# A decoder layer on one core: the last attention iteration interleaved with the first cross batches, the first two batches ordered anew, and the result copy moved ahead on ScalarE

## What was changed

The last iteration (b = 7) is taken out of the loop on every engine, and its steps are mixed with the cross batches 0 and 1. For this, batch 0 has PSUM banks of its own, the buffer of the even batches' terms moves from pT to kk, the wrap copies and the cross sums wait and run by halves, and the GpSimd work that stood there (qm's memset, wide_low(0), wide_low(1)) moves behind. At the start, the order of the first two batches is new on all engines, with the dummy matmuls (keep_warm) taken out of the iterations. On ScalarE, values_out(b) goes ahead of high_queries, norm_cols and norm_high.

```diff
-        z = [over(pT[:, :, :, :, :], 0, [P, KC, TK, H, HD]),
+        z = [over(kk[:, :, :, :, :], 0, [P, KC, TK, H, HD]),
-        res2 = at("res2", "kT", 960, [P, 2, D])
+        res2 = at("res2", "vext", 0, [P, 2, D])
-        x2T = at("x2T", "av", 96, [P, 2, KC, P])
+        x2T = over(pT[:, :, :, :, :], 512, [P, 2, KC, P])
+        def x1T_bank(b):
+            return b % 2 if b else 4
+        def query_bank(b):
+            return 2 + b % 2 if b else 5
...
             # GpSimd
-            for b in range(B):
+            for b in range(B - 1):
+                if b == 0:
+                    pool.wait_ge(s["var1_ready"], 2)
+                    nc.gpsimd.tensor_tensor(rstd1[:, 2:4], var1[:, 2:4], power[:, 2:4], ALU.pow
...
-            wrap_products(B - 1)
-            nc.gpsimd.memset(qm[:, :], 0.0).then_inc(s["route_queries_zeroed"], 1)
...
-            for b in range(2):
-                for c in range(KC):
-                    pair_terms(b, c)
-                if b == 0:
-                    wide_low(0)
-            attn_rstd(B - 1)
-            wide_low(1)
+            wrap_products(B - 2)
+            x_bias(B - 1)
+            wrap_products(B - 1, (0,))
+            pair_terms(0, 0)
+            wrap_products(B - 1, (1,))
+            attn_rstd(B - 2)
+            select(B - 1, 0)
+            select(B - 1, 1)
+            pair_terms(0, 1)
+            select(B - 1, 2)
+            select(B - 1, 3)
+            pair_terms(1, 0)
+            pair_terms(1, 1)
             for b in range(B):
                 pool.wait_ge(s["var3_ready"], b + 1)
                 nc.gpsimd.tensor_tensor(rstd3[:, :], var3[:, :], power[:, 0:1], ALU.pow).then_inc(s["rstd3_ready"], 1)
+                if b == 1:
+                    attn_rstd(B - 1)
                 if b + 2 < B:
                     pair_terms(b + 2, 0)
...
+                if b == 0:
+                    wide_low(0)
+                    wide_low(1)
+                    pool.wait_ge(s["x_bias_ready"], B)
+                    pool.wait_ge(s["xhat_ready"], B)
+                    nc.gpsimd.memset(qm[:, :], 0.0).then_inc(s["route_queries_zeroed"], 1)
                 if b < B - 1:
                     wide_low(b + 2)
...
             # ScalarE
+            conv_out(0, 0)
+            k_cols(1)
+            max_rows(0)
+            rounded_keys(1)
+            conv_out(0, 1)
+            rounded_queries(1)
+            probs(0, 0)
+            probs(0, 1)
+            conv_out(1, 0)
+            probs(0, 2)
+            probs(0, 3)
+            high_keys(1)
+            high_queries(1)
+            norm_cols(2)
+            values_out(0)
+            conv_out(1, 1)
+            norm_high(2)
+            for b in range(1, B - 1):
...
                 conv_out(2 * b + 1, 1)
-                if b + 1 < B:
-                    high_cols(b + 1)
+                high_keys(b + 1)
+                values_out(b)
+                high_queries(b + 1)
                 if b + 2 < B:
                     norm_cols(b + 2)
                     norm_high(b + 2)
-                values_out(b)
...
             # VectorE
+            dve.wait_ge(s["loaded_ctx0"], 16)
+            kv_products(0)
             dve.wait_ge(s["loaded_cols"], 16)
             q_cols(0)
+            skip_weights(0)
             v_rows(0)
...
-                    variances(2, B)
+                    variances(2, 4)
...
+            for r in range(RG):
+                row_max(B - 1, r)
+            attn_norm(B - 2)
+            cross_products(0, 0)
+            attn_res(B - 2)
+            cross_products(0, 1)
+            attn_out(B - 2)
+            cross_products(1, 0)
+            cross_products(1, 1)
+            cross_res(0)
+            cross_products(2, 0)
             attn_norm(B - 1)
-            for c in range(KC):
-                cross_products(0, c)
-            for c in range(KC):
-                cross_products(1, c)
+            cross_out(0)
+            cross_products(2, 1)
+            cross_res(1)
             attn_res(B - 1)
+            cross_products(3, 0)
+            cross_out(1)
             attn_out(B - 1)
-            for b in range(B):
+            cross_products(3, 1)
+            for b in range(2, B):
                 cross_res(b)
...
             # TensorE
+            scores(0)
+            x_transpose(1)
+            conv(0, 0)
+            project_keys(1)
+            project_queries(1)
+            max_transpose(0)
+            conv(0, 1)
+            scores_t(0)
+            conv(1, 0)
+            project_values(1)
+            values(0, 0)
+            values(0, 1)
+            scores(1)
+            x_transpose(2)
+            values(0, 2)
+            values(0, 3)
+            conv(1, 1)
...
             def x2_transpose(b):
                 pe.wait_ge(s["x2_ready"], b + 1)
-                if b >= 1:
+                if b == 0:
+                    pe.wait_ge(s["residual2_ready"], B)
+                else:
                     pe.wait_ge(s["x2T_ready"], 2 * b)
...
-            pe.wait_ge(s["exp_ready"], RG * B)
+            conv(2 * B - 2, 0)
             cross_queries(0)
+            values_transpose(B - 2)
+            conv(2 * B - 2, 1)
+            max_transpose(B - 1)
+            out_project(B - 2)
+            conv(2 * B - 1, 0)
+            out_project2(B - 2)
+            conv(2 * B - 1, 1)
+            scores_t(B - 1)
+            cross_sum(0, 0)
+            values(B - 1, 0)
+            values(B - 1, 1)
             cross_queries(1)
+            cross_sum(0, 1)
+            values(B - 1, 2)
+            values(B - 1, 3)
+            cross_queries(2)
+            cross_sum(1, 0)
             values_transpose(B - 1)
+            cross_sum(1, 1)
             out_project(B - 1)
+            cross_queries(3)
             out_project2(B - 1)
```

More of the change, by code:

```diff
@@ L417, in attn_rstd, with wrap_products @@
                 nc.gpsimd.tensor_tensor(rstd2[:, :], var2[:, :], power[:, 0:1], ALU.pow).then_inc(s["rstd2_ready"], 1)
-            def wrap_products(b):
-                pool.wait_ge(s["Y_ready"], 2 * KC * (b + 1))
-                for c in range(KC):
+            def wrap_products(b, chunks=range(KC)):
+                for c in chunks:
+                    pool.wait_ge(s["Y_ready"], 2 * KC * b + KC + c + 1)
                     yv = Y[:, c, 2 * b:2 * b + 2, :, 1:1 + WR, :].rearrange("p h b d i -> p (h b) d i")
@@ L429, in _, with select, x_bias @@
             low(wv_lo[:, :, :], w_sb["v"][:, :, :], wv_hi[:, :, :], (s["wv_hi_ready"], 1), "wv_lo_ready")
-            for b in range(B):
-                if FIRST_SPLIT <= b + 1 < B:
-                    norm_low(b + 1)
-                for r in range(RG):
[L435 to L439, removed]
+            def select(b, r):
+                pool.wait_ge(s["exp_ready"], RG * b + r + 1)
+                nc.gpsimd.affine_select(out=pT[:, r, :, :, :].rearrange("p t e q -> p (t e) q"),
+                                        in_=pT[:, r, :, :, :].rearrange("p t e q -> p (t e) q"),
+                                        compare_op=ALU.is_ge, fill=0.0, base=0, pattern=[[0, KC * 2], [1, P]],
+                                        channel_multiplier=-1).then_inc(s["probs_ready"], 1)
+            def x_bias(b):
+                nc.gpsimd.tensor_tensor(xb_sb[:, b, :], x_sb[:, b, :], bo_row[:, :], ALU.add
+                                        ).then_inc(s["x_bias_ready"], 1)
+            for b in range(B - 1):
+                if FIRST_SPLIT <= b + 1:
+                    norm_low(b + 1)
+                if b == 0:
+                    pool.wait_ge(s["var1_ready"], 2)
+                    nc.gpsimd.tensor_tensor(rstd1[:, 2:4], var1[:, 2:4], power[:, 2:4], ALU.pow
+                                            ).then_inc(s["rstd1_ready"], 1)
+                if b == 2:
+                    pool.wait_ge(s["var1_ready"], 3)
+                    nc.gpsimd.tensor_tensor(rstd1[:, 4:B], var1[:, 4:B], power[:, 4:B], ALU.pow
+                                            ).then_inc(s["rstd1_ready"], 1)
+                for r in range(RG):
+                    select(b, r)
                 if b >= 1:
@@ L614, in _ @@
             k_cols(0)
-            rounded_cols(0)
-            high_cols(0)
+            rounded_keys(0)
+            rounded_queries(0)
+            high_keys(0)
+            high_queries(0)
             norm_cols(1)
@@ L619, in _ @@
             nc.scalar.copy(wv_hi[:, :, :], w_sb["v"][:, :, :]).then_inc(s["wv_hi_ready"], 1)
[L620 to L624 removed]
+            conv_out(0, 0)
[16 more added lines that the diff above has]
+            for b in range(1, B - 1):
+                conv_out(2 * b, 0)
+                k_cols(b + 1)
                 max_rows(b)
[L626 to L629, removed]
+                conv_out(2 * b, 1)
+                act.wait_ge(s["avT_in_psum"], b)
+                nc.scalar.copy(avT[:, :, :], avT_ps).then_inc(s["avT_ready"], 1)
                 probs(b, 0)
                 probs(b, 1)
[L632 to L633 removed]
```

(145 more changed lines are left out.)

31 lines of the change are left out of this document (15 added, 16 removed).

## The computation

```python
x = layernorm(x + attn(x))        # 16 heads of 16, causal, pre-normalised input
x = layernorm(x + cross(ctx, ctx, x))
x = layernorm(x + ffn(x))         # 8 of 512 experts by product keys, plus a gated MLP of 1024

def cross(k, v, q):               # 16 heads of 8 rows, L = 256
    kv  = einsum('bhil,bhjl->bijhl', k, v)
    y   = irfft(rfft(kv, 2 * L) * rfft(ssm_kernel, 2 * L))[..., :L]     # a causal convolution along L
    out = y + kv * D
    return einsum('bijhl,bhil->bjhl', out, q)
```

## Where the time went without the edit

| what | value |
| --- | --- |
| time, median of 3 | 265.7 us |
| the profiled execution: its time, its span | 264.16 us, 262.4 us |
| busy: PE, PEld, DVE, ACT, POOL | 234.7, 192.5, 190.8, 125.5, 141.4 us |
| PE busy in 10:20, 20:30, 30:40 us | 7.47, 7.98, 8.91 us |
| PE busy in 40:50, 50:60, 60:70 us | 8.60, 8.59, 8.59 us |
| PE busy in 100:110, 110:120 us | 8.55, 7.44 us |
| PE busy in 120:125, 125:130, 130:135 us | 5.00, 2.85, 5.00 us |
| DVE busy in the same three | 4.23, 4.79, 3.28 us |
| granted TensorE clock in the same three | 1.00, 0.92, 0.74 |
| PE busy in 135:200 us | 65.00 us |
| POOL subtraction of 128x512 (hT_lo), mean of one | 1352 ns |
| the transposes of the head values (L1243): busy, idle before | 5.2 us, 9.6 us, of it 9.5 for ScalarE's copy (L606) |

### One profiled run, no edit

The page is one execution under the profiler, slowest core; times in us unless marked ns, Lnnn a source line. Parts: engine busy times, 40 slices in busy tenths (PEclk is TensorE's granted clock), DMA queues, the critical chain, the costliest instruction groups (busy, mean ns, idle before and its releaser), DMA issues.

```text
span 262.4 us, 5628 instructions
## 1 busy us (share of the span) xinstructions
PE 234.7 (89%) x2128; PEld 192.5 (73%) x2128; DVE 190.8 (73%) x474; ACT 125.5 (48%) x297; POOL 141.4 (54%) x208
## 2 busy tenths in 40 slices
PE   8588697979797979878699999999999999999991
PEld 2464485857676766547699998888888688999991
DVE  4287857687669675548979953899999985777644
ACT  1453657666675857466246277544385423111100
POOL 3348629394757657597568889012325664333211
PEclk9999999999999999999889999999999999999997
DMA  6994000000000003560000000000000000000001
GB/s 179 386 348 121 2 0 5 2 0 2 0 2 2 1 2 129 217 219 0 2 0 1 2 0 4 1 0 0 2 0 0 1 2 0 20 22 21 22 22 58
DMA packets 9210, 11.84 MB, mean 45 GB/s; under 512 B 864, under 2 KB 8032, under 8 KB 9184
## 3 DMA queue, kind: packets, MB, share of 16 engines
q1 hardware_dynamic: 8896, 11.21, 12.7%
q10 hardware_dynamic: 288, 0.27, 0.5%
HBM read 10.43 MB, written 1.05 MB: 44 GB/s over the span
## 4 chain that ended last, share of the span: by engine, by line
PE 71%; DVE 10%; ACT 8%; POOL 5%; issue 4%; DMA 1%; POOLq 0%; DVEq 0%; ACTq 0%
PE ps L1136 10%; PE ps L1137 10%; PE ps L1135 10%; PE ps L1270 9%; PE ps L1348 8%; PE ps L1145 6%; PE ps L1257 3%; PE ps L1220 2%; ACT xnT L558 2%; PE ps L1236 2%; PE ps L1243 1%; POOL pT L436 1%; PE ps L1368 1%; PE ps L1396 1%; PE ps L1458 1%
## 5 line engine op out<-in xcount | busy, mean ns | idle before, releaser
L436 POOL TENSOR_SCALAR_AFFINE_SELECT pT<-pT 128x512 f32<-128x512 f32 x32 | 24.1, 778 | 35.4 <-ACT pT L597 35.4
L1270 PE MATMUL ps<-kv,toep 128*128 128x288 f32 x96 | 30.0, 422 | 0.5 <-ACT Y L610 0.5
L525 POOL TENSOR_TENSOR hT_lo<-gs,hT_hi 128x512 fp32r<-128x512 f32 x9 | 12.2, 1352 | 30.1 <-ACT hT_hi L724 30.1
L610 ACT COPY Y<-ps 128x320 f32<-128x320 f32 x32 | 14.4, 448 | 25.1 <-PE ps L1270 25.1
L842 DVE TENSOR_REDUCE negmax<-ps 128x4 bf16<-128x512 f32 x32 | 19.8, 681 | 1.4 <-PE ps L1194 1.4
L597 ACT ACTIVATE pT<-ps 128x512 f32<-128x512 f32 x32 | 17.3, 599 | 5.9 <-PE ps L1220 5.9
L1270 PEld LDWEIGHTS ps<-kv,toep 128*128 128x128 f32 x96 | 16.2, 189 | 5.0 <-issue 2.1
L719 ACT ACTIVATE gs<-ps 128x512 f32<-128x512 f32 x16 | 9.6, 599 | 19.6 <-PE ps L1137 19.6
L1135 PE MATMUL ps<-down_hi,hT_lo 128*128 128x256 f32 x64 | 18.2, 284 | 0.0
L520 POOL TENSOR_TENSOR rstd<-var,power 128x1 f32<-128x1 f32 x8 | 4.4, 550 | 25.4 <-DVE var L1089 25.4
L1136 PE MATMUL ps<-down_hi,hT_hi 128*128 128x256 f32 x64 | 18.0, 282 | 0.0
(11 more groups left out here) (215 smaller groups left out, 747.8 us busy)
## 6 DMA issues: line engine op xcount, KB each, us to landing
toep<-in_L_xattn_ssm_kernel SPq DMA_DIRECT2D x4, 512.0 KB, 9.3
kk<-in_ctx SPq DMA_DIRECT2D x1, 1152.0 KB, 9.4
gate_sb<-in_L_ffn_gate_w SPq DMA_DIRECT2D x1, 1024.0 KB, 4.8
up_sb<-in_L_ffn_up_w SPq DMA_DIRECT2D x1, 1024.0 KB, 8.4
down_sb<-in_L_ffn_down_w SPq DMA_DIRECT2D x1, 1024.0 KB, 5.7
out<-y_out SPq DMA_DIRECT2D x8, 128.0 KB, 1.7
x_sb<-in_x SPq DMA_DIRECT2D x1, 768.0 KB, 10.7
deT<-in_L_ffn_down_embed SPq DMA_DIRECT2D x1, 512.0 KB, 7.9
```

The costliest lines, as they stand in the source:

```text
L436: nc.gpsimd.affine_select(out=pT[:, r, :, :, :].rearrange("p t e q -> p (t e) q"), in_=pT[:, r, :, :, :].rearrange("p t e q -> p (t e) q") ...
L525: nc.gpsimd.tensor_tensor(hT_lo[:, m, 512 * g:512 * (g + 1)], gs[:, u % 3, :], hT_hi[:, m, 512 * g:512 * (g + 1)], ALU.subtract).then_inc( ...
L610: nc.scalar.copy(Y[:, c, h, :, :, WR:YW].rearrange("p b d i -> p (b d) i"), conv_ps.rearrange("p (b i) -> p b i", i=HD)).then_inc(s["Y_rea ...
L1270: last = M(conv_ps.rearrange("p (b n) -> p b n", n=NPR)[:, :, 0:NU], toep[:, h, d * P:(d + 1) * P], kv[:, h // 2 % 2, k, h % 2, :, :, :].r ...
```

## Expected

TensorE was taken to bound the kernel where the change acts (busy 8.6 of 10 us in the attention iterations). Start 4, middle 6 and end 3.5 us sum to 13.5 us off 265.7: 252.2 us, range 248.0 to 257.5.

## Timing with the edit

Faster: a run takes 2.8% less time than it did.

The changed kernel takes 258.03 us (median of 4 runs, 257.05 to 258.63) against 265.54 us (4 runs, 264.29 to 265.86). The ratio is 0.9722, with a 95% interval of 0.9673 to 0.9771. It is faster by 7.5 us, and it misses the forecast of 252.2 us by almost 6. The two profiled executions are nearer to each other (spans 262.4 and 256.9 us, 5.5 apart): single runs of one kernel differ by 1 to 2 us, and the profile of the changed kernel is of its longest run (258.63 us), whose mean granted TensorE clock of 0.974 is the lowest of its four. Among the runs further down, one of the four of the copy alone (266.27 us) and one of the kernel before beside it (270.09 us) ran at a lower granted clock than the others (0.955 and 0.956) and stand in no ratio.

A forecast was written before the change was run, and what follows sets the result against it.

The forecast's parts named there:

- Takes four of six statistics out of the stretch ahead of the second score maximum: Start, VectorE: four statistics of about 0.55 us each leave that stretch; part of the 4 us counted on there.
- The products of the first context slice: Start: 1.55 us of products, run late at 19.29, put into VectorE's 3.30 us idle gap before q_cols(0).
- Five such waits at 1.2 us: 6 us: Middle: the head values' transpose waits 1.40 us for ScalarE's result copy; placing it ahead saves 6 us in all.
- the next candidate named: Middle: after the copy, the normalised columns for project_keys come at about 43.3, just in time; scores end at 42.2.
- can start near 110: End: interleaved, VectorE's cross products of batch 0 start near 110 instead of 116.65; 3.5 us counted on there.
- can hold cross_out(1) for 2 to 3 us: End, GpSimd: three low parts (about 1.35 us each) and a memset ahead of rstd3(1) delay cross_out(1) by 2 to 3 us.
- should only shift: Feed-forward stage, behind the attention and cross batches: it should only shift; no saving was counted there.

The follow-up runs named there:

- the copy alone: The kernel before, with only ScalarE's result copy moved ahead of qT_hi, norm_cols and norm_high from iteration 1 on: 261.46 us, ratio 0.985.

## Afterwards

### Why the prediction was right or wrong

The prediction was right in its direction and wrong in its size: 252.2 us were forecast, within 248.0 to 257.5, and 258.03 us measured. Its sum was 4 us at the start, 6 in the middle and 3.5 at the end; the middle is where it failed.

The main cause of the outcome: the change shortens the start by about 3.7 us and the last iteration with the cross batches by 3.0, and the result copy moved ahead takes 1.0 us off an iteration that nothing else holds. But VectorE's order gives back what the copy brings. The change puts 2.2 us of statistics between VectorE's last wait and the score maximum of the next batch. In every second iteration 1.7 us of skip terms stand there too, as they did before, when TensorE's wait for the copy hid them. TensorE now stands idle for both. With only these two pieces of work put into places where VectorE had waited, the changed kernel took 252.88 us (ratio 0.9556 instead of 0.9722), and the five steps in the middle took 57.7 us instead of 63.3 (before the change: 62.4).

Point by point:

- "Takes four of six statistics out of the stretch ahead of the second score maximum", 4 us at the start. Right in size: 3.7 us in the profiled run, and 3.4 us in two profiles with the same start (one with ScalarE's copy put back, one with GpSimd's memset and low parts spread out). It depends on the clock: the kernel before kept a granted clock of 1.00 there and reached iteration 1's projection at 36.52 us; with nothing changed but the copy, and a low clock at 8 to 11 us as in the changed kernel (32.83), it was at 37.91, and beside that the gain is an estimated 5.1 us. One part did not go as forecast. The products of the first context slice were to fill VectorE's idle time ahead of the queries of batch 0 (q_cols(0)), but they had to wait 2.4 us for their DMA. In the changed kernel's profile the low clock held TensorE's projection back until 11.9 us, and so they cost nothing. With the clock up, q_cols(0) started at 11.02 and 11.22 us instead of 10.29, when the projection had been done since 10.2.
- "Five such waits at 1.2 us: 6 us" in the middle. This is the step that failed, by about 7 us: 0.9 us were lost there. Of the 7, about 3.9 are the statistics (1.5 of them the clock of this execution), 2.2 are the three steps that the skip terms lengthen by 0.7 each, and 0.7 is the price of 1.2 us a wait, which was 1.0. The wait for the copy did go (5.6 us over four iterations before, none after), and the next candidate named, the normalised columns, did become the limit at 11.43 us an iteration, 1.0 us less than 12.47. What was not seen is where the statistics land: the prediction counted their leaving the first iteration and not their coming into the next one. There the step became 16.06 us, from 12.46 (14.6 in two profiles in which the clock did not fall behind it). Moved ahead into a wait of VectorE for TensorE, they let it fall to 12.15 us, and the kernel to 254.67 us.
- The same step left out a second thing: how much slack the removed wait had given to others. Before, TensorE waited 1.4 us for the copy in each iteration, and VectorE's skip terms (1.7 us in every second one) hid behind it; all steps were 12.5 us. With the copy ahead, an iteration with skip terms takes 12.1 and one without 11.4. The kernel before with nothing changed but the copy shows the same (steps of 11.4 to 11.6 and of 12.05 and 12.17 us), in all 260.9 us. With the statistics moved ahead, moving the skip terms an iteration earlier only moved the long steps (254.18 us, against 252.0 expected). Moving them ahead of VectorE's wait for the projection made every step short (11.4 to 11.8 us).
- Products of batch 0 "can start near 110" and 3.5 us at the end. Near: they start at 106.97, and 3.0 us came off. The interleaving was not undone by itself, so this is read from the traces: 55.8 us with the old order in two profiles, 52.8 with the new one.
- GpSimd's three low parts and a memset in one piece ahead of the reciprocal root of batch 1 "can hold cross_out(1) for 2 to 3 us". Right: VectorE's last step of batch 1 (cross_out(1)) waited 2.89 us, and TensorE 2.85 with it, and behind it the sum of batch 3 takes 4.43 us where later ones take 3.13. Yet the block is not the reason for the miss. With it broken up the kernel took 256.66 us, 1.4 less, and its runs overlap with those of the changed kernel. I had expected 4 us of that run: GpSimd has the same low parts to make, and TensorE waited 1.72 us a batch later instead. What was gained is mostly the clock that then did not fall.
- The feed-forward part "should only shift". Right: 107.6 and 107.9 us.

The Trainium skill, Perfetto Trace Analysis, section Optimization Strategy, says that a kernel whose busiest engine changes from stage to stage may gain from interleaving those stages. The traces agree: the stretch of the last iteration and the cross batches went from 55.81 to 52.84 us.

### What to carry to other kernels

Work that is moved has a place it leaves and a place it comes to, and both are to be priced: here the dear stretch was the one between VectorE's last wait and the next result that others needed, and the cheap one was right ahead of a wait. 2.2 us of statistics cost about 2.4 us of idle TensorE in the one (and in one execution 1.5 us of clock), and nothing in the other. Before a wait is taken away, look at what hides behind it: the saving is the distance to the next event that arrives, iteration by iteration, and not the length of the wait. And a block broken up on an engine that has the same work to do in the same time mostly moves the wait; here 1.4 us, hardly more than the noise, came of an expected 4.

### What the runs showed of the hardware

- A gap in TensorE's work costs more than its length, and not in every execution. Behind the same 2.4 us of idle time ahead of the transpose of the row maxima (2.39 and 2.40 us), the changed kernel's granted clock was 0.70 from 44 to 48 us and the next four convolution products took 1.62 us; in the kernel with GpSimd's memset and low parts spread out, which is the same up to there, it was 1.00 and they took 1.21 us. The step was 16.06 us in the one and 14.61 in the other. Behind the gap of 2.83 to 2.85 us in the cross batches the clock fell in all five profiles that have it, and the sum of batch 3 took 3.98 to 5.32 us in TensorE's timelines; where the gap was 0.34 us it took 3.29. The Trainium skill, TensorE: Matmul & The Clock Gate, section HAM oscillation — how this bites in real kernels, tells of a kernel in which TensorE's waits for DMA let its clock fall, so that the work behind them starts slow; the two gaps of the changed kernel that were followed by a low clock agree, and the gap of 2.40 us that was not shows that it need not happen.
- The first projections differ in the same way, with the same work ahead of them in TensorE's order: 2.07 us in the profile before, 3.58 us after, where the granted clock was 0.50 between 9 and 11 us (the lower level, 1.2 GHz). In the kernel with the copy put back, which starts like the changed one, the clock was 1.00 from 8 to 12 us and TensorE was busy for 2.05 us of it; there it fell later, to 0.50 from 13 to 16 us. Of the eight profiles only that of the kernel before has 1.00 all through 8 to 20 us. So 1 to 2 us between two profiles can be the clock alone, and the comparison of steps within a trace is the surer one. The Trainium skill, TensorE: Matmul & The Clock Gate, section What's actually happening, says that the number of slow products at the start varies from run to run of one kernel; these traces agree.
- On GpSimd the memset of 128x2048 took 1.80 us and a subtraction of 128x512 1.26 us. Beside steps of 4 us a batch, two such subtractions (2.50 us) ahead of a small operation on the path still made VectorE wait 1.13 us.
